# Fifteen state-space loads issued between the two adjacency loads of an eight-layer kernel

## The edit

The call that issues the fifteen state-space loads moves from behind the loop over the two adjacencies to between them. The lists of the engines, the waits and the zero products are the same.

```diff
             for b in range(B):
                 sp.dma_start(env.adj_in[:, b, :, :], adj[b]).then_inc(env.adj_loaded[b], 16)
-            load_mamba(sp)
+                if b == 0:
+                    load_mamba(sp)
             load_gnn(sp, 1)
             load_moe(sp)
             load_weights(sp, 0)
```

## The program it belongs to

```python
x, adj, nodemask            # (16, 512, 128) f32, (16, 512, 512) int32, (16, 512) f32
x = x + _L0_gnn_ref(_layernorm(x), adj, nodemask, L0_gnn_W, L0_gnn_a)
x = x + _L0_ffn_ref(_layernorm(x), L0_ffn_W_in, L0_ffn_conv_w, ...)     # the state-space layer
x = x + _L1_gnn_ref(_layernorm(x), adj, ...)
x = x + _L1_ffn_ref(...)
...

def _L0_gnn_ref(h, adj, mask, W, a):
    Wh = jnp.einsum('bni,io->bno', h, W)
    f1, f2 = Wh @ a[:Fout, 0], Wh @ a[Fout:, 0]
    e = jax.nn.leaky_relu(f1[:, :, None] + f2[:, None, :], negative_slope=0.2)
    scores = jnp.where(adj > 0, e, NEG_BIG)
    attention = jax.nn.softmax(scores, axis=2)
    h_prime = jnp.einsum('bij,bjo->bio', attention, Wh) * mask[:, :, None]
    return jax.nn.elu(h_prime)
```

## The kernel as it stood

| | before |
|---|---|
| time, median of 3 runs | 478.39 us |
| the profiled execution: its time, its span | 478.16 us, 476.4 us |
| spans of the eight cores | 470.4 to 476.4 us |
| busy: PE, DVE, ACT, POOL | 92%, 72%, 70%, 34% |
| of the chain that ended last: PE, DVE, ACT, DMA | 70%, 11%, 9%, 3% |
| wait of POOL L865 for the last state-space load | 11.6 us, until 23.4 us |

### Its profile

The page is one execution under the profiler, slowest core; times in us unless marked ns, Lnnn a source line. Parts: engine busy times, 40 slices in busy tenths (PEclk is TensorE's granted clock), DMA queues, the critical chain, the costliest instruction groups (busy, mean ns, idle before and its releaser), DMA issues.

```text
span 476.4 us, 7607 instructions; the slowest of 8 cores (470.4 to 476.4 us)
## 1 busy us (share of the span) xinstructions
PE 436.5 (92%) x2391; PEld 309.3 (65%) x2391; DVE 342.9 (72%) x885; ACT 332.0 (70%) x644; POOL 164.1 (34%) x270
## 2 busy tenths in 40 slices
PE   6899999997988997799999999898878899999995
PEld 2477676664755555477777777675656677777773
DVE  3986647858767896866876778697789466785564
ACT  1576788725724546679876778987887997677772
POOL 5083173752133105106920176006149943100000
PEclk9899989979989999999999999999999999999998
DMA  6832202005514420003100434230000211002210
GB/s 173 217 66 52 89 1 90 2 0 163 154 41 148 136 72 1 2 0 113 44 23 25 131 103 105 83 89 1 1 2 0 92 45 36 10 32 83 56 31 22
DMA packets 30680, 30.19 MB, mean 63 GB/s; under 512 B 5216, under 2 KB 20352, under 8 KB 30640
## 3 DMA queue, kind: packets, MB, share of 16 engines
q1 hardware_dynamic: 30640, 29.71, 21.5%
HBM read 29.06 MB, written 0.64 MB: 62 GB/s over the span
## 4 chain that ended last, share of the span: by engine, by line
PE 70%; DVE 11%; ACT 9%; issue 5%; DMA 3%; POOL 1%; SPq 1%; DVEq 0%; ACTq 0%; POOLq 0%
PE bank L715 6%; PE bank L717 6%; PE bank L716 6%; PE bank L727 5%; PE bank L732 4%; PE bank L734 4%; PE bank L733 4%; PE bank L415 4%; PE bank L69 4%; ACT score L236 3%; DMA probT<-in_adj 3%; PE bank L425 3%; PE bank L384 2%; DVE m_scaled_y L635 2%; ACT probT L218 2%
## 5 line engine op out<-in xcount | busy, mean ns | idle before, releaser
L647 DVE TENSOR_TENSOR hl<-m_h,hh 128x512 fp32r<-128x512 f32 x96 | 68.9, 727 | 41.4 <-ACT m_h L572 40.8
L572 ACT ACTIVATE m_h<-bank,m_b 128x512 f32<-128x512 f32 x112 | 77.0, 688 | 9.5 <-PE bank L717 9.5
L571 ACT ACTIVATE hh<-bank,m_b 128x512 fp32r<-128x512 f32 x96 | 66.7, 694 | 23.8 <-PE bank L717 12.5
L715 PE MATMUL bank<-m_xh,w1h 128*128 128x512 f32 x128 | 62.4, 487 | 2.6 <-ACT m_h L572 2.0
L69 PE MATMUL bank<-zero_tile 128*128 128x512 bf16 x171 | 50.3, 416 | 9.7 <-DVE g_z_least L303 3.6
L717 PE MATMUL bank<-m_xh,w1l 128*128 128x512 f32 x128 | 50.5, 395 | 0.0
L716 PE MATMUL bank<-m_xl,w1h 128*128 128x512 f32 x128 | 50.1, 391 | 0.0
L303 DVE CUSTOM_DVE_ANT_0 score<-bank,mask 128x512 f32<-128x512 f32 x56 | 38.3, 686 | 12.5 <-PE bank L384 12.0
L218 ACT COPY probT<-bank 128x512 f32<-128x512 f32 x56 | 32.6, 584 | 20.6 <-PE bank L415 20.5
L309 DVE SCALAR_TENSOR_TENSOR score<-score 128x512 f32<-128x512 f32 x56 | 40.0, 714 | 0.0
L732 PE MATMUL bank<-hh,w2h 128*128 128x512 f32 x96 | 39.4, 410 | 0.0
(11 more groups left out here) (242 smaller groups left out, 979.0 us busy)
## 6 DMA issues: line engine op xcount, KB each, us to landing
m_w_rows<-expert_weights SPq DMA_DIRECT2D x48, 256.0 KB, 3.3
w_raw<-in_L_ffn_W SPq DMA_DIRECT2D x32, 256.0 KB, 3.8
probT<-in_adj SPq DMA_DIRECT2D x2, 1024.0 KB, 11.3
probT<-decay_sums SPq DMA_DIRECT2D x8, 256.0 KB, 3.8
w_tap<-in_L_ffn_conv_w SPq DMA_DIRECT2D x4, 192.0 KB, 5.3
X<-in_x SPq DMA_DIRECT2D x2, 256.0 KB, 5.1
f_w_raw<-in_L_ffn_w SPq DMA_DIRECT2D x8, 64.0 KB, 2.3
f_w<-in_L_ffn_w SPq DMA_DIRECT2D x8, 64.0 KB, 2.7
```

Source lines behind the costliest of these rows:

```text
L571: nc.scalar.activation(hh[:, s % HR, :], ps(env.h_bank[use]), ACT.Gelu, bias=w.b1[l][:, g:g + 1])
L572: nc.scalar.activation(h[:, slot(l, b, g), :], ps(env.h_bank[use]), ACT.Gelu, bias=w.b1[l][:, g:g + 1]).then_inc(drained, 1)
L647: nc.vector.tensor_tensor(hl[:, s % HR, :], h[:, slot(l, b, g), :], hh[:, s % HR, :].bitcast(F32), ALU.subtract)\
L715: nc.tensor.matmul(ps(env.h_bank[use]), w.w1h[l][:, e, cols], xh[:, b, :], start=True, stop=False)
```

## On the chip

Slower: a run takes 2.1% more time than it did.

| | before | after |
|---|---|---|
| time, median of 4 runs | 478.45 us | 487.9 us (486.39 to 489.32) |
| ratio after to before, with its 95% interval | | 1.0207 (1.0186 to 1.0228) |
| the profiled execution: its time, its span | 478.16 us, 476.4 us | 489.32 us, 487.6 us |
| spans of the eight cores, and their mean | 470.4 to 476.4 us, 473.0 us | 479.2 to 487.6 us, 482.6 us |
| second adjacency issued, mean of the cores | 3.8 us | 14.0 us |

The kernel became 2.1% slower. (In some executions of every kernel here the cores of one die take longer at a lower granted clock; all medians and means of this document are over the executions without that.) The slowest core is core 5 now; it was core 1. Every core shows the same thing: graph 1's mask starts 6.2 to 8.7 us later. The two parts of the loss are in the last rows of the table: 7.7 us until the mask, and 1.6 us more behind it.

A forecast was written before the change was run, and what follows sets the result against it. The start was taken as bound by the second adjacency's load until 16.39 us, then TensorE busy without a break; 478.4 + 6.5 (later landing) - 0.7 (given back) + 0.3 (lower clock) = 484.5 us, range 481.5 to 487.5.

The forecast's parts named there:

- main mechanism: VectorE's list puts graph 1's mask ahead of all scores, so each microsecond of later second-adjacency landing delays the whole attention.
- the landing: Second adjacency's load, issued behind the fifteen state-space loads: lands at about 22.9 us, 6.5 us later than before.
- a part given back: At the first scores: some 0.7 us of the 6.5 come back, as first score products and TensorE's early work are done.
- the lower clock: After the longer idle time, a lower granted clock may cost 0.3 us.
- the transfer of the second adjacency: Time for the second adjacency to land, taken as 5.3 us like each of the four last loads.
- The two halves of this term: Second adjacency's landing: the fifteen issues through at 17.0 to 18.2 us, then 5.3 us for its transfer.
- The two small terms: Behind the second adjacency's landing: 0.7 us come back from early work done, and a lower clock costs 0.3 us.
- The delay is carried to the end: Behind the first scores TensorE is busy without a break, so the delay reaches the kernel's end, at 484.5 us.
- What is gained lies off the path: First adjacency and state-space weights land sooner, but scores no longer wait for that mask and the set-up was off the chain.
- The way to the other side: Fifteen issues shrink to about 0.5 us each, adjacency lands within 1 us of 16.4 us: 478.5 us; within 0.2%, chance 0.04.

## Looking back

### Why the prediction was wrong

The prediction was slower by 6.1 us, to 484.5, with 487.5 as the upper end; the kernel became slower by 9.45 us, to 487.9. The direction and the main mechanism were right; three terms of the sum were too favourable, the landing by 1.2 us, a part given back by 0.7 us and the lower clock by 1.2 us. The largest step that failed is the transfer of the second adjacency, put at 5.3 us and measured at 9.4 us.

**The mechanism: the load that lands later holds up everything, because VectorE's list has graph 1's mask ahead of all scores.** This is the main cause of the loss, and it was shown. VectorE's wait for the second adjacency grew from 0.6 us (core 1 before) to 8.88 us (core 5 after), and from 0.4 to 8.2 us in the mean of the cores. With that mask moved behind the first scores of graph 0, and the loads left where the change put them, the kernel took 481.23 us instead of 487.9, and the cores' mean span came to within 0.9 us of that of before. The same move in the kernel before changed nothing (478.13 us against 478.49).

**The landing: 22.9 us, 6.5 us later.** It was 23.4 us in the mean of the cores and 24.6 on the slowest; 7.7 us later in the mean. The two halves of this term were both wrong, in opposite directions. The issues were foreseen to last until 17.0 to 18.2 us; they were through at 14.0 us in the mean (on core 5 the four taps were issued in 1.84 us, on core 1 before in 4.41). The transfer was taken over from the 5.3 us of the four tap loads (192 KB each, the last of the fifteen); from issue to the start of the mask it took 9.4 us in the mean. The 5.3 us was the median of four loads that took 4.6 to 7.5 us, not the time of each, and of loads that stood in another queue: the same taps show 6.8 us after the change (core 5). A landing time in the profile is the state of the queue at that moment and no property of a load. When the adjacency was issued, seven of the eight loads just ahead of it had still to land in the mean, which the sum left out: the four small ones that spread 16 or 512 bytes over the partitions landed between 13.2 and 16.3 us, the taps by 20.3 us, and the adjacency 3.1 us behind them. With the taps issued behind the adjacency its mask starts at 20.8 us instead of 23.4, and with the four small ones behind it at 22.0 us. These gains, 2.6 and 1.4 us, are less than the 4.0 and 3.1 us that the two groups took in the changed kernel, since what was left ahead then landed more slowly.

The Trainium skill, "DMA: Bandwidth & Descriptors", section "Queues, rings and completion order", says that each DMA engine takes the descriptors of one ring in order, while the completions need not be in that order. The trace fits both: the adjacency landed 9.4 us after its issue but only 3.1 us behind the last of the loads ahead of it, and the first state-space load landed at 11.5 us in the mean, ahead of the first adjacency (12.3 us), which had been issued before it.

**0.7 us come back, since the early work is done.** Nothing came back. The early work of TensorE was done by 18.6 us, but behind the mask VectorE sets the pace with the same chain of scores, which had not been shortened: from the start of the mask to the first score it took 1.3 us in the mean before and 1.4 us after.

**A lower clock costs 0.3 us.** This term was too small. TensorE stood idle for 8.07 us on the slowest core, its granted clock was 0.50, the lower level of 1.2 GHz, between 24 and 34 us, and from the mask to the next layer's first statistics took 21.4 us instead of 19.9 in the mean of the cores. When 30 products of the zero tile were put into the wait, in the kernel after, five cores kept the clock and needed 20.0 us, and the three whose clock fell needed 21.5 us. So this term is 1.5 us. The time of that kernel, 488.49 us, was no shorter, so this is shown for the stretch and not for the whole. The two small terms together were forecast at -0.4 us and came to +1.6 us; with the 7.7 us this makes 9.3 us, against 9.45 measured.

The Trainium skill, "TensorE: Matmul & The Clock Gate", section "HAM oscillation — how this bites in real kernels", describes this pattern: a wait for a DMA lets the clock fall, and the work behind it starts at the low rate. The traces agree: four transposes took 1.06 us after the wait and 0.60 us before the change.

**The delay is carried to the end.** That held: 9.3 us at the start of the state-space layer, 9.7 us at 327 us.

**What is gained lies off the path: the first adjacency and the state-space weights land sooner.** The first adjacency did not: 12.5 us before and 12.3 us after, mean of the cores. The last tap did, at 20.3 us instead of 22.5, and as foreseen it gave nothing back.

**The way to the other side (478.5 us): all issues at their shortest and the adjacency in time.** The issues did get shorter, in the mean of the cores by 3.3 us (the fifteen were through at 17.3 us before and at 14.0 us after), but not to 0.5 us each, and the adjacency did not land in time, since the transfers and not the issues were then what it stood behind.

What stays open: why the four small loads leave the DMA engines idle (one row read by all partitions is common to them and the taps, and the taps replaced by loads of 128 rows did not remove the stretch), and why so differently by core (they took 0.9 us on core 4 and 5.2 us on core 3; whether it matters that all eight cores read such rows at the same time was not tested). It is open too why with the mask moved the slowest core is still 2.7 us above the kernel before while the mean is 0.9 us above.

### What to carry to other kernels

Before a load is moved in a queue, find the first instruction that waits for it in each engine's fixed list, and all that stands behind that instruction without needing the load: here graph 0 waited for graph 1's data. A load's new landing depends on all that is still outstanding ahead of it, small loads that spread one row over the partitions included, and not on the landing time that a neighbour shows (5.3 us there, 9.4 us here). If a new wait of TensorE is several microseconds long, add the slow start behind it, here 1.5 us for a wait of 7.2 us in the mean.

### What the runs showed of the hardware

- Four loads of 70 KB in all, each spreading 16 or 512 bytes over 128 partitions, took 3.1 us of the queue in the mean (13.2 to 16.3 us) and 0.9 to 5.2 us by core, and on one core the rate fell to 1 GB/s, with the DMA engines 5% busy from 14 to 18 us. A load of 128 times 8 bytes from different places shortly before them (nw, landed 0.2 to 0.4 us behind its forerunner) did not do that.
- The landing of one and the same load varies: with identical loads, graph 1's mask started at 21.8 to 25.4 us on the cores of one execution and at 22.7 to 27.9 us on those of another. In the kernel before, where the adjacency was early in the queue, it was 14.4 to 16.6 us.
- The first adjacency did not land sooner with 1 MB less behind it: graph 0's mask starts at 12.8 us before and at 12.7 us after, mean of the cores.
